# Folding the FFN's token-shift mix and gate constants into its weights in a two-layer transformer kernel

**Trace summary.** The page is one execution under the profiler, slowest core; times in us unless marked ns, Lnnn a source line. Parts: engine busy times, 40 slices in busy tenths (PEclk is TensorE's granted clock), DMA queues, the critical chain, the costliest instruction groups (busy, mean ns, idle before and its releaser), DMA issues.

```text
span 818.7 us, 17394 instructions
## 1 busy us (share of the span) xinstructions
PE 669.4 (82%) x5408; PEld 284.4 (35%) x5408; DVE 621.4 (76%) x2568; ACT 557.3 (68%) x1217; POOL 480.1 (59%) x842
## 2 busy tenths in 40 slices
PE   2288888979888888987889898988989898989863
PEld 0123233424333343433434343433434343334232
DVE  3276879888696987978798988969697989869321
ACT  2236776867676687776778687867677786867711
POOL 2355656857385684846576685838486776734311
PEclk9998999999999999998999999999999999989785
DMA  6423232422223232331323232231323232310200
GB/s 199 125 65 128 70 127 52 132 65 84 67 67 128 51 131 62 102 92 29 128 70 127 51 128 70 100 93 50 104 70 127 70 128 52 123 35 26 82 13 14
DMA packets 58108, 70.28 MB, mean 86 GB/s; under 512 B 5792, under 2 KB 43552, under 8 KB 57888
## 3 DMA queue, kind: packets, MB, share of 16 engines
q1 hardware_dynamic: 58016, 69.16, 28.5%
HBM read 29.03 MB, written 27.26 MB: 69 GB/s over the span
## 4 chain that ended last, share of the span: by engine, by line
PE 28%; POOL 26%; DMA 13%; ACT 10%; SPq 9%; issue 9%; DVE 4%; POOLq 0%; ACTq 0%; DVEq 0%
PE pv L392 8%; DMA aug<-terms 7%; POOL probs L815 6%; SPq L289 5%; PE shared L420 5%; POOL qk_rest L862 4%; POOL parts L864 4%; POOL qk_rest L849 4%; PE p L360 4%; ACT probs L506 4%; DMA terms<-parts 4%; POOL qk_rot L853 4%; SPq L311 3%; PE p L376 3%; PE shared L451 2%
## 5 line engine op out<-in xcount | busy, mean ns | idle before, releaser
L636 DVE CUSTOM_DVE_ANT_0 spill<-p,causal 128x128 bf16<-128x128 f32 (+3 forms) x1024 | 449.6, 484 | 108.1 <-PE p L360 101.2
L506 ACT ACTIVATE probs<-p 128x512 f32<-128x512 f32 (+2 forms) x768 | 369.6, 530 | 65.9 <-PE p L376 65.6
L815 POOL TENSOR_SCALAR_AFFINE_SELECT probs<-probs 128x512 f32<-128x512 f32 x256 | 168.4, 663 | 232.3 <-ACT probs L506 230.5
L360 PE MATMUL p<-aug 48*128 48x256 bf16 (+3 forms) x1024 | 240.2, 316 | 59.3 <-DMA aug<-terms 33.8
L376 PE MATMUL p<-aug 51*128 51x512 bf16 (+3 forms) x1024 | 232.2, 312 | 15.2 <-ACT probs L506 10.4
L392 PE MATMUL pv<-probs,v_aug 128*32 128x512 f32 (+3 forms) x2048 | 202.2, 469 | 1.0 <-ACT o_t L514 1.0
L360 PEld LDWEIGHTS p<-aug 48*128 48x128 bf16 x1024 | 70.6, 96 | 244.9 <-DVE rmax L636 143.4
L636 DVE DVE_READ_ACCUMULATOR2_ANT rmax<- 128x1 f32 x1024 | 84.0, 82 | 0.1
L376 PEld LDWEIGHTS p<-aug 51*128 51x128 bf16 x1024 | 67.9, 95 | 40.7 <-ACT probs L506 29.2
L392 PEld LDWEIGHTS pv<-probs,v_aug 128*32 128x32 f32 x2048 | 41.3, 110 | 61.1 <-issue 56.8
L439 PE MATMUL shared<-ident,o_t 128*128 128x128 f32 x256 | 42.0, 287 | 6.5 <-DVE attn L679 5.7
(11 more groups left out here) (70 smaller groups left out, 774.8 us busy)
## 6 DMA issues: line engine op xcount, KB each, us to landing
aug<-terms SPq DMA_DIRECT2D x128, 192.0 KB, 3.5
terms<-parts SPq DMA_DIRECT2D x32, 384.0 KB, 3.0
terms<-parts SPq DMA_DIRECT2D x32, 256.0 KB, 2.9
qk_sw<-qk SPq DMA_DIRECT2D x30, 256.0 KB, 3.6
terms<-parts SPq DMA_DIRECT2D x32, 128.0 KB, 3.0
aug<-nmax_t SPq DMA_DIRECT2D x256, 3.0 KB
w_qkv<-w_all SPq DMA_DIRECT2D x16, 192.0 KB, 2.2
x_sb<-in_x SPq DMA_DIRECT2D x8, 256.0 KB, 5.7
```

What stands on the lines that cost most here:

```text
L360: last = pe.matmul(out[:, n_, :], aug[row:row + TERM_ROWS, 0, pair, qt * P:(qt + 1) * P], aug[row:row + TERM_ROWS, 1, pair, 0:length], sta ...
L506: act.activation(dst, src, ACT.Exp).then_inc(exp_done, 1)
L636: last = dve.tensor_tensor_reduce(out=spill[:, g % 2, GH * P * (qt * (qt + 1) // 2) + j * length:GH * P * (qt * (qt + 1) // 2) + (j + 1) * ...
L815: pool.affine_select(out=blk, in_=blk, compare_op=ALU.is_ge, fill=0.0, base=0, pattern=[[0, GH], [1, P]], channel_multiplier=-1).then_inc( ...
```

**Starting point.**

- median of three runs: 819.6 us (818.97 to 823.86)
- the profiled execution: 820.81 us, span 818.7 us
- TensorE matmul busy: 669.4 us (82%)
- VectorE busy: 621.4 us (76%)
- ScalarE busy: 557.3 us (68%)
- GpSimd busy: 480.1 us (59%)
- mean granted TensorE clock: 0.942 of full speed
- the gate's affine step on VectorE (`gate1`): 6.7 us, 16 passes of 420 ns
- chain of waits, share of the span: PE 28%, POOL 26%, DMA 13%, ACT 10%, SPq 9%, issue 9%, DVE 4%

**Task.**

```python
def ffn(x, W_r, W_k, W_v, mu_r, mu_k):
    x_prev = jnp.concatenate([jnp.zeros((B, 1, C), x.dtype), x[:, :-1, :]], axis=1)
    xr = mu_r * x + (1.0 - mu_r) * x_prev
    xk = mu_k * x + (1.0 - mu_k) * x_prev
    r = jax.nn.sigmoid(jnp.einsum('btc,dc->btd', xr, W_r))
    k = jnp.einsum('btc,dc->btd', xk, W_k)
    k_act = jnp.square(jax.nn.relu(k))
    return r * jnp.einsum('btc,dc->btd', k_act, W_v)

x = x + attn_a(layernorm(x)); x = x + ffn(layernorm(x), ...)
x = x + attn_b(layernorm(x)); x = x + ffn(layernorm(x), ...)
```

**Change tried.**

`mu`, `1 - mu` and the gate's 0.5 are multiplied into copies of the FFN weights once, on VectorE, at the first unit. Key and gate products take `fx` and `fx` shifted by a column in two accumulating matmuls. The tiles `fd`, `f_xk`, `f_xr` and `gate1` and the four passes that wrote them are gone; the gating multiplies (tanh + 1) by the value product in one pass, with 0.5 in the value weights.

```diff
                 elif name == "fk":
-                    pe.wait_ge(f_xk_done, due(pe, v + 1))
+                    pe.wait_ge(taken["fx_t"], due(pe, v + 1))
+                    pe.wait_ge(weights_mixed, 5)
...
-                    last = pe.matmul(shared[:, :], w_ffn[:, tile_t(1)], f_xk[:, :], start=True, stop=True)
+                    for old in range(2):
+                        last = pe.matmul(shared[:, :], w_mix[:, 1, old, :], fx[:, 1 - old:1 - old + SEQ],
+                                         start=(old == 0), stop=(old == 1))
                 elif name == "fr":
-                    pe.wait_ge(f_xr_done, due(pe, v + 1))
...
                     for t in range(TILES):
-                        last = pe.matmul(shared[:, tile_t(t)], f_xr[:, tile_t(t)], w_ffn[:, tile_t(0)], start=True, stop=True)
+                        for old in range(2):
+                            at = t * P + 1 - old
+                            last = pe.matmul(shared[:, tile_t(t)], fx[:, at:at + P], w_mix[:, 0, old, :],
+                                             start=(old == 0), stop=(old == 1))
...
-                        last = pe.matmul(shared[:, tile_t(t)], k_sq[:, tile_t(t)], w_ffn[:, tile_t(2)], start=True, stop=True)
+                        last = pe.matmul(shared[:, tile_t(t)], k_sq[:, tile_t(t)], w_v2[:, :], start=True, stop=True)
...
                 elif name == "fx_t":
-                    act.wait_ge(f_xk_done, due(act, v))
-                    act.wait_ge(f_xr_done, due(act, v))
+                    act.wait_ge(made["fk"], due(act, v))
+                    act.wait_ge(made["fr"], due(act, v))
...
-            def shift_diff(v):
...
-                dve.tensor_tensor(fd[:, :], fx[:, 1:1 + SEQ], fx[:, 0:SEQ], ALU.subtract).then_inc(f_diff, 1)
...
-            def mix(v, k):
...
-                dve.scalar_tensor_tensor(out=dst[:, :], in0=fd[:, :], scalar=mu[:, k:k + 1], in1=fx[:, 0:SEQ],
-                                         op0=ALU.mult, op1=ALU.add).then_inc(done, 1)
...
-            def open_gate(v):
...
-                dve.tensor_scalar(gate1[:, :], gate[:, :], 0.5, 0.5, ALU.mult, ALU.add).then_inc(gate_done, 1)
...
             def use_gate(v):
...
-                dve.tensor_tensor(gated[:, :], shared[:, :], gate1[:, :], ALU.mult).then_inc(taken["fv"], 1)
+                dve.scalar_tensor_tensor(out=gated[:, :], in0=gate[:, :], scalar=1.0, in1=shared[:, :],
+                                         op0=ALU.add, op1=ALU.mult).then_inc(taken["fv"], 1)
...
             def body(u):
+                if u == 0:
+                    mix_weights()
...
+            def mix_weights():
...
+                dve.wait_ge(const_in, 32)
+                dve.tensor_scalar(not_mu[:, :], mu[:, :], -1.0, 1.0, ALU.mult, ALU.add).then_inc(mu_turned, 1)
+                dve.wait_ge(mu_turned, 1)
+                for k in range(2):
+                    for old in range(2):
+                        scale = (mu, not_mu)[old][:, k:k + 1]
+                        dve.tensor_scalar(w_mix[:, k, old, :], w_ffn[:, k * DM:(k + 1) * DM], scale, None,
+                                          ALU.mult).then_inc(weights_mixed, 1)
+                dve.tensor_scalar(w_v2[:, :], w_ffn[:, 2 * DM:3 * DM], 0.5, None, ALU.mult).then_inc(weights_mixed, 1)
```

More of the change, by code:

```diff
@@ L112, in build @@
         mu = sb("mu", [P, 2])
+        not_mu = sb("not_mu", [P, 2])
+        w_mix = sb("w_mix", [P, 2, 2, DM])
+        w_v2 = sb("w_v2", [P, DM])
         rope = sb("rope", [P, LAYERS * 2 * 2 * SEQ])
@@ L148, in build @@
         fx = sb("fx", [P, 1 + SEQ])
-        fd = sb("fd", [P, SEQ])
-        f_xk = sb("f_xk", [P, SEQ])
-        f_xr = sb("f_xr", [P, SEQ])
         k_relu = sb("k_relu", [P, SEQ])
@@ L154, in build @@
         gate = sb("gate", [P, SEQ])
-        gate1 = sb("gate1", [P, SEQ])
         gated = sb("gated", [P, SEQ])
@@ L193, in build @@
         rsum_done = sem("rsum_done")
-        f_diff, f_xk_done, f_xr_done, sq_done = sem("f_diff"), sem("f_xk_done"), sem("f_xr_done"), sem("sq_done")
-        gate_done, gated_done = sem("gate_done"), sem("gated_done")
+        sq_done = sem("sq_done")
+        mu_turned, weights_mixed = sem("mu_turned"), sem("weights_mixed")
         out_done = sem("out_done")
@@ L553, in take @@
                 elif name == "fr":
-                    act.wait_ge(gate_done, due(act, v))
+                    act.wait_ge(taken["fv"], due(act, v))
                     act.wait_ge(made[name], due(act, v + 1))
@@ L700, in rotate_cos @@
                 dve.tensor_tensor(qk_rot[:, half], qk[:, half], rope_table(v, 0, side), ALU.mult).then_inc(rope_c, 1)
-            def shift_diff(v):
[L704 to L708, removed]
-                dve.tensor_tensor(fd[:, :], fx[:, 1:1 + SEQ], fx[:, 0:SEQ], ALU.subtract).then_inc(f_diff, 1)
-            def mix(v, k):
[L713 to L717, removed]
-                dve.scalar_tensor_tensor(out=dst[:, :], in0=fd[:, :], scalar=mu[:, k:k + 1], in1=fx[:, 0:SEQ],
-                                         op0=ALU.mult, op1=ALU.add).then_inc(done, 1)
-            def open_gate(v):
-                if not active(v):
-                    return
-                dve.wait_ge(taken["fr"], due(dve, v + 1))
-                dve.tensor_scalar(gate1[:, :], gate[:, :], 0.5, 0.5, ALU.mult, ALU.add).then_inc(gate_done, 1)
             def use_gate(v):
@@ L731, in use_gate @@
                 dve.wait_ge(x_ready, due(dve, BATCH + v))
-                dve.wait_ge(gate_done, due(dve, v + 1))
+                dve.wait_ge(taken["fr"], due(dve, v + 1))
                 dve.wait_ge(made["fv"], due(dve, v + 1))
-                dve.tensor_tensor(gated[:, :], shared[:, :], gate1[:, :], ALU.mult).then_inc(taken["fv"], 1)
+                dve.scalar_tensor_tensor(out=gated[:, :], in0=gate[:, :], scalar=1.0, in1=shared[:, :],
+                                         op0=ALU.add, op1=ALU.mult).then_inc(taken["fv"], 1)
             def body(u):
+                if u == 0:
+                    mix_weights()
                 for s in range(SLOTS):
@@ L753, in body @@
                             mean_var(u - 2, 1)
[L754 to L761, removed]
                         if s == 2 and i == 8:
```

**Estimate beforehand.** VectorE set the pace of the stretch where FFN meets rotation; TensorE would become its limit. From 14.5 to 13.0 us, 1.5 us a unit over 16 units saves 24 us: 819.6 to about 795 us, range 780 to 814.

**Effect.** Run time went down by 1.1%.

The changed kernel took 810.87 us, the median of four runs (809.08 to 814.23), against 820.73 us for the kernel before in four runs of its own. The ratio is 0.9893, with a 95% interval from 0.9851 to 0.9935: about 10 us faster, where 24.6 us were forecast. Ratios here leave out executions more than 1.5% above the fastest of the same kernel; there is one, of 815.97 us, with the buffers moved by 64 bytes.

The account below looks back on a forecast made before the run.

Parts of the forecast that it names:

- VectorE's passes lay on the path: Where FFN meets query-key rotation: four VectorE passes go, 79.1 us or 4.9 us a unit; difference and key mix on the chain.
- 1.5 us a unit would be saved in that stretch: Second of four stretches of every unit: falls from 14.5 to 13.0 us, over 16 units 24 us.
- the added matmuls cost 2.15 us a unit: TensorE in that stretch: second key product 1.06 us, eight more gate matmuls 1.09 us, 34 us in all.
- the other stretches keep their limits: The unit's stretches outside the one where FFN meets rotation: their limits stay as before; no gain or loss was counted.
- The rival: Added TensorE matmuls come on top, VectorE's time was covered: half of 34 us stays, about 836 us; slower by over 1%: 0.09.
- The folding of the weights: Done once: about 1 us, off the path.

**Why the prediction was right in direction and wrong in size.**

**The main cause of the measured outcome.** Taking VectorE's passes out is worth 43 us, the second products on TensorE cost 22 us of it, and about 10 us more are lost because the new weight tiles moved the attention's buffers off a multiple of 1024 bytes, by which a write to HBM in every unit fell from about 380 GB/s (377 to 382) to 338 to 340 GB/s. By runs on one chip: the kernel before took 823.4 us; with the passes gone, the second products left out and the buffers aligned it took 780.2 us (43.2 less), with as many matmuls as before (5408); with the second products in, 801.9 us (21.7 more). The step from the aligned to the unaligned kernel is 0.9734 to 0.9893 of the time of before, 1.6% or 13 us by ratios and 9 us by medians (801.9 and 810.9 us, in two sets of runs, in which the kernel before stood at 823.4 and 820.7 us). On one chip, 32 bytes of shift alone cost the kernel before 12.9 us. 43 less 22 less about 10 is about 11; the change brought 9.9 us.

**That VectorE's passes lay on the path: right.** With them gone and the second products left out, the way from the copy of `fx` to the square fell from 12.39 to 9.09 us in the mean. The forecast read it from the chain, where the difference of x and the shifted x (`fd`) and the key mix (`f_xk`) stood with 2.73 and 2.30 us. The 2.73 us are not typical: the difference took 0.69 us in 14 of 16 units, and 2.61 and 2.73 us in two. The key mix is: 2.36 or 2.37 us in all 13 units that have a rotation beside it, against 0.75 us in the last three, which have none. In most units TensorE waited 1.32 us for it, and in seven 0.73 or 0.74 us for the gate's mix, over the kernel 18.5 and 5.2 us:

```profile
L462 PE MATMUL shared<-f_xk,w_ffn 128*128 128x512 f32 x32 | 23.3, 817 | 18.5 <-DVE f_xk L718 18.5
L468 PE MATMUL shared<-w_ffn,f_xr 128*128 128x128 f32 x128 | 21.6, 319 | 6.2 <-DVE f_xr L718 5.2 <-ACT k_relu L552 1.0
```

The timeline of the kernel before shows one of the two bad units:

```profile
368.58 2.35 POOL L849 TENSOR_TENSOR qk_rest<-qk_sw,rope 128x1024 f32<-128x1024 f32 x1
...
368.75 2.73 DVE L709 TENSOR_TENSOR fd<-fx 128x512 f32<-128x512 f32 x1 [0.24 <-ACT fx L548]
...
371.88 2.37 DVE L718 SCALAR_TENSOR_TENSOR f_xk<-fd,mu,fx 128x512 f32<-128x512 f32 x1
...
372.01 0.39 PE L360 MATMUL p<-aug 48*128 48x512 bf16 x1 [2.44 <-DVE rmax L636]
...
374.30 2.08 PE L462 MATMUL shared<-f_xk,w_ffn 128*128 128x512 f32 x2 [0.89 <-DVE f_xk L718]
```

The difference waited under GpSimd's rotation (2.73 us, against 0.69 us), the row maxima behind it could not run, TensorE stood still for 2.44 us, and then ran at 0.50 of its full clock, the 1.2 GHz level, in the window from 373 to 379 us. The same two key matmuls took 2.08 us there and the two of the kernel with one product 1.13 us at full clock. In that unit the way from the copy of `fx` to the square is 15.0 us; in units at full clock it was 11.57 us before and is 10.70 us after. Over the middle of the kernel (163.5 to 683.0 us before, 165.9 to 671.9 us after) the mean granted clock rose from 0.96 to 0.98. In six of the twelve units the granted clock in this stretch was 0.77 to 0.86 before, and the stretch took 12.3 to 15.0 us; after, it was 1.00 in all twelve. So of the 1.69 us that a unit gained there, 0.87 us came at full clock, and the rest from stalls and clock falls that no longer come.

**That 1.5 us a unit would be saved in that stretch: right as a mean, but not by the sum behind it, and not in all 16 units.** It was worked out as the stretch falling from 14.5 to 13.0 us, with TensorE as its new limit. It fell to 13.5 us in the unit looked at, the mean from the copy of `fx` to the square by 1.69 us, and TensorE was the limit: without the second products the same way was 8.95 us in most units, against 10.70 us. At full clock the saving was 0.87 us, and the mean came to 1.69 us only because stalls and falls of the clock went too, which the forecast did not price: the match with 1.5 us is partly luck. The last three units, for which 1.5 us each had been counted, gained nothing (see the smaller terms).

**That the added matmuls cost 2.15 us a unit: a fifth too high.** Left out, they gave back 1.75 us in the stretch at full clock, and 21.7 us in the whole kernel, 1.4 us for each of 16 units.

**That "the other stretches keep their limits": the step that failed.** The sum held only engine work, put the rest of the kernel's change at nothing, and so had 24 us where about 10 came. The rest had moved in memory. The six DMA issues that write a unit's query and key terms took 3.30 us before and 3.87 us after, and the way from the last term to the next unit's first transpose 12.46 and 13.04 us; it has no slack, since TensorE waits for the data behind it (idle 33.8 us before and 41.4 us after for the terms read back). With an unused tile of 480 bytes behind the new weights the buffers were aligned again, and the kernel took 0.9734 of the time of before, 797.8 us on the scale of 819.6 us, against the forecast of 795 us: 21.8 us of the 24.6 us that were forecast. Without the change at all, a tile of 32 bytes made the kernel before 1.8% slower.

The Trainium skill, in the page "DMA: Bandwidth & Descriptors", section "How a descriptor splits into AXI transactions", says that a transaction must start on 256 bytes, so that a descriptor which starts elsewhere begins at the boundary below and costs additional beats. By that rule a row of 1024 bytes that starts 32 bytes past such a boundary takes five transactions and 33 beats in place of four and 32, an estimate from that section. The trace agrees as far as it was tried (32 and 64 bytes past are both slow, 338 and 340 GB/s; on a multiple of 1024, which is one of 256 too, it is 382 GB/s), though no run here shows that the line is 256 bytes and not 128, 512 or 1024. The loss is 11% of the rate, where the beats alone would make it 3%; whether the fifth transaction is the reason, no run here shows either.

**The rival, 836 us if the added matmuls came on top of covered VectorE time: wrong.** TensorE did become the limit, but VectorE's time had not been covered: taking it out alone was worth 43 us.

**Smaller terms.** These are read from one profiled execution of each kernel. From the square of the thirteenth unit on the kernel before took 119.6 us and the kernel after 125.1 us. Of these 5.5 us, 5.2 us lie in the last three units, on the way from the copy of `fx` to the square: 9.36, 9.10 and 5.23 us before, 11.18, 12.42 and 5.32 us after. These units have no rotation beside the FFN, so VectorE's mixes took 0.75 us each there and there was little to gain from them, while the second products came on top. How much they cost hangs on the clock: the 12.42 us came at a mean granted clock of 0.68, and with the buffers aligned the same unit took 9.23 us at 0.96. In the last unit of the kernel after four key matmuls took 3.75 us and sixteen gate matmuls 3.78 us, where two and eight had taken 2.08 and 2.05 us, all at the lower level. Up to the first FFN's square the kernel after is 1.7 us slower (144.9 and 146.6 us). With the buffers aligned it took 146.1 us, and with the second products left out too 145.1 us, so the second products make most of it and the alignment about 0.5 us. The folding of the weights took 4.8 us of VectorE instead of the 1 us that was forecast, but was off the path as forecast: with it in, those 145.1 us are 0.2 us above the kernel before.

**What to carry to other kernels.**

A change that adds or drops tiles moves all tiles allocated behind them; where a buffer feeds large DMAs on the critical path, look at the byte at which it starts before and after, or allocate new tiles last, before judging the change. When all engines are near their limits, moving work from one to another is worth only the difference: here 43 us of VectorE for 22 us of TensorE. A stall of TensorE can be dearer than its length: here the granted clock stood at its lower level, 0.50, in the 6 us behind a stall of 2.44 us.

**What was unexpected of the hardware.**

- The start of an SBUF buffer changed the rate of a write to HBM with rows of 1024 bytes: 377 to 382 GB/s on a multiple of 1024 bytes, 338 to 340 GB/s at 32 and 64 bytes past a multiple of 256. The issues on the queue stretched with it, in most units from 3.30 to 3.88 us for six.
- VectorE's passes with two operands from SBUF waited for GpSimd's (the difference 0.69 us alone, 2.73 us beside, the key mix 0.75 and 2.37 us), while the row maxima, which read PSUM and SBUF, did not (0.54 us beside it). It went the other way too: where the difference started first, at 417.33 us, it took its 0.69 us, and the rotation's pass from 417.40 us on took 2.83 us instead of 2.37 us. Over the kernel the rotation's passes took 2688 and 2579 ns in the mean before and 2367 and 2351 ns once VectorE's mixes were gone. The Trainium skill, in the page "SBUF — State Buffer", section "SBUF: two separate sides", says that such VectorE passes and GpSimd's share one pair of ports under an exclusive lock, which whichever starts first holds for the whole instruction; the trace agrees, for the held difference ended at 371.48 us, behind the rotation's pass, which ended at 370.93 us.
- Four key matmuls and sixteen gate matmuls of float32 took 1.99 and 2.05 us at full clock (2.4 GHz), 3.75 and 3.78 us at the lower level (1.2 GHz).
